# Constants, first inputs and waits at the stage boundaries of a five-stage fused kernel

### What does this kernel compute?

```python
# layer 0: attention over all rows of an image
theta, phi, g = conv1x1(x, w_theta), conv1x1(x, w_phi), conv1x1(x, w_g)   # 128 channels each, with biases
th, gg = theta.reshape(B, 8192, 64), g.reshape(B, 8192, 64)
attn = softmax(th @ phi.reshape(B, 8192, 64).transpose(0, 2, 1))
x = conv1x1((attn @ gg).reshape(B, 128, 64, 64), w_out) + x
# layer 1: attention in windows of 8 x 8 pixels, a depthwise 9 x 9 convolution of v, and an MLP
q, k, v = split(layernorm(x) @ qkv_w.T + qkv_b)            # 8 heads, per window
out = softmax(4 * q @ k.T + bias) @ v
out = (out + depthwise_conv_9x9(v) + gaze_b) @ proj_w.T + proj_b
x = x + out
x = x + gelu(layernorm(x) @ fc1_w.T + fc1_b) @ fc2_w.T + fc2_b
```

### Which lines change?

- Layer 0: the load of `wqk_sb` gets a semaphore of its own, and TensorE's first projection waits for that alone. The wait for the other five loads moves to the first projection of the values, the wait for `ident_bf` to its first use.
- The five constants and the first two input tiles of the window attention are loaded in layer 0, while its second image is computed.
- Window attention: TensorE no longer waits for the scaled query bias (`setup_done` 2), only for the two small memsets (`setup_done` 1). The wait for the last stores of the attention's output leaves the end of the block for VectorE's queue in the convolution.
- Convolution: only the two edges of `conv_v_ch` are cleared. `flip_sb` is loaded here and no longer in the turn.

```diff
 def nonlocal_part(...):
-            pe.wait_ge(weights_landed, 16 * LOADS)
-            pe.wait_ge(ident_ready, 1)
+            pe.wait_ge(wqk_landed, 16)
...
                 def project_values(c):
+                    if c == 0:
+                        pe.wait_ge(weights_landed, 16 * LOADS)
...
                 pe.wait_ge(y_ready, b * GROUPS + 1)
+                pe.wait_ge(ident_ready, 1)
                 shift_rows(b, 0)
...
         def _(sp):
...
+                else:
+                    for dst, src in constants:
+                        sp.dma_start(dst, src).then_inc(constants_landed, 16)
+                    sp.wait_ge(y_stored, 16 * (GROUPS + 1))
+                    for k in range(2):
+                        sp.dma_start(inputs[:, k], x1[0].rearrange("(k p) n -> p k n", p=P)[
+                            :, :, bass.ts(k, CHUNK)]).then_inc(inputs_landed[k], 16)
...
 def window_part(...):
         def _(sp):
-            for dst, src in ((vec_sb[:], vec), (qkvw_sb[:], qkvw.rearrange("(k p) o -> p k o", p=P)), (bv_sb[:], bv),
-                             (rpb_sb[:], rpb), (ident_sb[:], ident)):
-                sp.dma_start(dst, src).then_inc(weights_landed, 16)
...
-            load(0, 0, 0)
-            load(0, 1, 1)
             sp.wait_ge(band_zeroed, 1)
...
             for k in range(2):
                 sp.wait_ge(v_stored[k], 16 * 2 * (W // WS) * (TILES // 2) + 1)
-                sp.wait_ge(o_stored[k], 16 * (TILES // 2) + 1)
...
             pe.wait_ge(weights_landed, 16 * LOADS)
-            pe.wait_ge(setup_done, 2)
+            pe.wait_ge(setup_done, 1)
...
 def conv_part(...):
         def _(sp):
+            sp.dma_start(flip_sb[:], flip).then_inc(flip_landed, 16)
...
-            nc.gpsimd.memset(v_ch[:], 0.0).then_inc(padding_done, 1)
+            for edge in (slice(0, GK // 2), slice(GK // 2 - 1 + W, PADW)):
+                nc.gpsimd.memset(v_ch[:, :, :, :, :, edge].rearrange("p s k c b w -> p (s k c b) w"), 0.0).then_inc(
+                    padding_done, 1)
...
             split(0, 0)
             split(1, 1)
+            for k in range(2):
+                dve.wait_ge(o_stored[k], 16 * (B * CHUNKS // 2) + 1)
...
 def turn_part(...):
         def _(sp):
-            sp.dma_start(flip_sb[:], flip).then_inc(flip_landed, 16)
```

More of the change, by code:

```diff
@@ L72, in bank_before, with nonlocal_part @@
     return next(i for i in range(j - 1, j - TILES, -1) if SCORE_BANK[i % TILES] == SCORE_BANK[j])
-def nonlocal_part(nc, x, wqk, bqk, wg, wout, vec, ident, x1):
+def nonlocal_part(nc, x, wqk, bqk, wg, wout, vec, ident, x1, constants, constants_landed, inputs, inputs_landed):
     with ExitStack() as ctx:
@@ L116, in nonlocal_part @@
         p_high = probs[:].bitcast(BF16).rearrange("p b (c two) -> p b c two", two=2)[:, :, :, 1]
+        wqk_landed = sem("wqk_landed")
         weights_landed = sem("weights_landed")
@@ L149, in nonlocal_part @@
         y_stored = sem("y_stored")
-        LOADS = 6
+        LOADS = 5
         def step_rows(t, n, r, lo):
@@ L329, in _ @@
         def _(act):
-            for dst, src in ((wqk_sb[:], wqk.rearrange("(k p) o -> p k o", p=P)), (bqk_sb[:], bqk),
-                             (wg_sb[:], wg.rearrange("(k p) o -> p k o", p=P)), (wout_sb[:], wout),
+            act.dma_start(wqk_sb[:], wqk.rearrange("(k p) o -> p k o", p=P)).then_inc(wqk_landed, 16)
+            for dst, src in ((bqk_sb[:], bqk), (wg_sb[:], wg.rearrange("(k p) o -> p k o", p=P)), (wout_sb[:], wout),
                              (vec_sb[:], vec), (ident_sb[:], ident)):
@@ L608, in load_band, with window_part @@
                                  band_landed[s], 16)
-def window_part(nc, x1, qkvw, bv, rpb, vec, ident, v_sb, o_att, taps, band, band_landed):
+def window_part(nc, x1, constants, weights_landed, x_in, x_landed, v_sb, o_att, o_stored, taps, band, band_landed):
     with ExitStack() as ctx:
@@ L620, in window_part @@
         PAIRS = CHUNK // P
[L623 to L627, removed]
+        vec_sb, qkvw_sb, bv_sb, rpb_sb, ident_sb = constants
         mean_w = sb("mean_w", [P, P])
         eps = sb("eps", [P, 1])
-        x_in = sb("x_in", [P, 2, KT, CHUNK])
         xc = sb("xc", [P, KT, CHUNK])
@@ L659, in window_part @@
         ob = [bank("ob0"), bank("ob1")]
-        weights_landed = sem("weights_landed2")
         setup_done = sem("setup_done")
         band_zeroed = sem("band_zeroed")
-        x_landed = [sem("xin_landed0"), sem("xin_landed1")]
         mean_done = sem("mean_done")
@@ L690, in window_part @@
         v_stored = [sem("v_stored0"), sem("v_stored1")]
-        o_stored = [sem("o_stored0"), sem("o_stored1")]
         LOADS = 5
@@ L1112, in _, with conv_part @@
                 denominators(TILES - 1, p)
-def conv_part(nc, v_sb, taps, band, band_landed, gz):
+def conv_part(nc, v_sb, taps, band, band_landed, gz, o_stored, flip, flip_sb, flip_landed):
     with ExitStack() as ctx:
@@ L1160, in _ @@
                 pool.sem_inc(s, n)
-            nc.gpsimd.memset(v_ch[:], 0.0).then_inc(padding_done, 1)
+            for edge in (slice(0, GK // 2), slice(GK // 2 - 1 + W, PADW)):
+                nc.gpsimd.memset(v_ch[:, :, :, :, :, edge].rearrange("p s k c b w -> p (s k c b) w"), 0.0).then_inc(
+                    padding_done, 1)
         @block.scalar
         def _(act):
-            act.wait_ge(padding_done, 1)
+            act.wait_ge(padding_done, 2)
             with act.Fori(0, GROUPS8 // 2) as j:
@@ L1206, in collect @@
                 nc.vector.tensor_copy(gz[:, bass.ds(4 * n, 4)], conv[s][:]).then_inc(gz_copied, 1)
-            dve.wait_ge(padding_done, 1)
+            dve.wait_ge(padding_done, 2)
             split(0, 0)
             split(1, 1)
+            for k in range(2):
+                dve.wait_ge(o_stored[k], 16 * (B * CHUNKS // 2) + 1)
             with dve.Fori(0, GROUPS8 // 2 - 1) as j:
@@ L1216, in _, with turn_part @@
                 collect(GROUPS8 - 2 + s, s)
-def turn_part(nc, gz, o_att, flip, osum, mlp_loads, mlp_weights_landed):
+def turn_part(nc, gz, o_att, flip_sb, flip_landed, osum, mlp_loads, mlp_weights_landed):
     with ExitStack() as ctx:
-        flip_sb = ctx.enter_context(nc.sbuf_tensor("flip_sb", [P, P], F32))
         turned = [ctx.enter_context(nc.psum_tensor(f"turned{k}", [P, 4, KT, H], F32)) for k in range(4)]
-        flip_landed = ctx.enter_context(nc.semaphore("flip_landed"))
         o_landed = [ctx.enter_context(nc.semaphore(f"o_landed{b}")) for b in range(B)]
@@ L1526, in program, with sb @@
     x1 = nc.dram_tensor("x1_scratch", (B, C, PIX), F32).ap()
-    nonlocal_part(nc, x, wqk, bqk, wg, wout, vec, ident, x1)
     o_att = nc.dram_tensor("o_scratch", (B, CHUNKS, C, CHUNK), F32).ap()
     with ExitStack() as ctx:
+        flip_sb = ctx.enter_context(nc.sbuf_tensor("flip_sb", [P, P], F32))
+        flip_landed = ctx.enter_context(nc.semaphore("flip_landed"))
         band_landed = [ctx.enter_context(nc.semaphore(f"band_landed{k}")) for k in range(BANDS)]
-        with nc.sbuf_tensor("band", [P, BANDS, 2, RUN], F32) as band, nc.sbuf_tensor("v_sb", [P, W, C], F32) as v_sb:
-            window_part(nc, x1, qkvw, bv, rpb, vec, ident, v_sb, o_att, taps, band, band_landed)
+        constants_landed = ctx.enter_context(nc.semaphore("constants_landed"))
+        inputs_landed = [ctx.enter_context(nc.semaphore(f"inputs_landed{k}")) for k in range(2)]
+        o_stored = [ctx.enter_context(nc.semaphore(f"o_stored{k}")) for k in range(2)]
+        with ExitStack() as until_conv:
+            def sb(name, shape):
+                return until_conv.enter_context(nc.sbuf_tensor(name, shape, F32))
+            constants = (sb("vec_sb2", [P, NVEC]), sb("qkvw_sb", [P, KT, 3 * C]), sb("bv_sb", [P, P]),
+                         sb("rpb_sb", [P, NH * WS * WS]), sb("ident_sb2", [P, P]))
+            inputs = sb("inputs", [P, 2, KT, CHUNK])
+            nonlocal_part(nc, x, wqk, bqk, wg, wout, vec, ident, x1, tuple(
+                (dst[:], src) for dst, src in zip(constants, (vec, qkvw.rearrange("(k p) o -> p k o", p=P), bv, rpb,
+                                                              ident))),
+                          constants_landed, inputs, inputs_landed)
+            band = sb("band", [P, BANDS, 2, RUN])
+            v_sb = sb("v_sb", [P, W, C])
+            window_part(nc, x1, constants, constants_landed, inputs, inputs_landed, v_sb, o_att, o_stored, taps, band,
+                        band_landed)
             gz = ctx.enter_context(nc.sbuf_tensor("gz", [P, P, B * W], F32, side="right"))
-            conv_part(nc, v_sb, taps, band, band_landed, gz)
+            conv_part(nc, v_sb, taps, band, band_landed, gz, o_stored, flip, flip_sb, flip_landed)
         osum = ctx.enter_context(nc.sbuf_tensor("osum", [P, KT, B * PIX], F32))
@@ L1542, in program @@
         mlp_weights_landed = ctx.enter_context(nc.semaphore("mlp_weights_landed"))
-        turn_part(nc, gz, o_att, flip, osum, (
+        turn_part(nc, gz, o_att, flip_sb, flip_landed, osum, (
```

### What did one profiled run look like?

One profiled execution on the slowest core, in us unless ns is written; L12 is line 12 of the kernel. 1 busy time (PEld: TensorE's weight loads), 2 busy tenths in 40 slices (PEclk: granted clock), 3 DMA queues, 4 the chain that ended last, 5 costly groups with the idle time before them and its releaser, 6 DMA issues. The chain is left out here.

```text
span 3437.8 us, 94097 instructions
## 1 busy us (share of the span) xinstructions
PE 3290.3 (96%) x35520; PEld 2035.6 (59%) x35520; DVE 2265.0 (66%) x2934; ACT 1731.6 (50%) x2998; POOL 2147.9 (62%) x2377
## 2 busy tenths in 40 slices
PE   7999999999999899999999999969997988999999
PEld 4566666666666556666666666635555985444444
DVE  6788888788886578878878888647775444222221
ACT  7455555555555745555555555536664521233322
POOL 6799999999999679999999999943333000000000
PEclk9999999999999999999999999989998999999999
DMA  2000000000000100000000000032221770101010
GB/s 73 1 14 6 6 6 12 6 6 12 6 7 14 45 2 8 12 6 6 12 6 6 12 6 6 14 84 81 73 73 55 200 216 19 37 24 37 24 37 19
DMA packets 71865, 110.98 MB, mean 32 GB/s; under 512 B 6592, under 2 KB 41920, under 8 KB 71744
## 3 DMA queue, kind: packets, MB, share of 16 engines
q1 hardware_dynamic: 66272, 100.26, 9.8%
q10 hardware_dynamic: 5472, 9.13, 0.8%
HBM read 75.81 MB, written 25.17 MB: 29 GB/s over the span
## 5 line engine op out<-in xcount | busy, mean ns | idle before, releaser
L433 POOL TENSOR_TENSOR p_low<-probs 128x384 bf16<-128x384 f32 x2048 | 1871.5, 937 | 191.5 <-ACT probs L343 105.0
L343 ACT ACTIVATE probs<-sT 128x512 f32<-128x512 f32 x2048 | 1112.0, 595 | 899.4 <-PE sT L200 898.7
L490 DVE TENSOR_REDUCE chunk_max<-s_max 128x1 f32<-128x1024 f32 x960 | 1174.6, 1224 | 387.5 <-PE s_max L190 381.6
L213 PE MATMUL acc<-g_sb,probs 128*128 128x129 bf16 x8192 | 861.7, 221 | 5.0 <-POOL p_low L433 4.4
L215 PE MATMUL acc<-g_sb,p_low 128*128 128x65 bf16 x8192 | 832.4, 193 | 0.0
L213 PEld LDWEIGHTS acc<-g_sb,probs 128*128 128x128 bf16 x8192 | 738.9, 98 | 132.0 <-POOL p_low L433 13.3
L215 PEld LDWEIGHTS acc<-g_sb,p_low 128*128 128x128 bf16 x8192 | 728.6, 98 | 120.3 <-issue 0.5
L199 PE MATMUL sT<-q,kh 128*128 (+1 forms) x2048 | 779.2, 380 | 0.0
L200 PE MATMUL sT<-q,kl 128*128 (+1 forms) x2048 | 777.5, 380 | 0.0
L190 PE MATMUL s_max<-kh,q 128*128 128x512 bf16 x1920 | 574.9, 381 | 6.7 <-DVE chunk_max L490 6.7
L496 DVE TENSOR_TENSOR p_low<-probs 128x256 bf16<-128x256 f32 x1024 | 512.9, 501 | 61.9 <-ACT probs L343 61.7
(11 more groups left out here) (108 smaller groups left out, 2719.8 us busy)
## 6 DMA issues: line engine op xcount, KB each, us to landing
band<-in_taps SPq DMA_DIRECT2D x128, 225.0 KB
x_ring<-in_x SPq DMA_DIRECT2D x16, 512.0 KB, 3.7
x_res<-in_x SPq DMA_DIRECT2D x32, 256.0 KB, 2.8
x_scratch<-y SPq DMA_DIRECT2D x32, 256.0 KB, 2.2
window_x_in<-x_scratch SPq DMA_DIRECT2D x16, 512.0 KB, 3.7
v_sb<-window_vt SPq DMA_DIRECT2D x256, 32.0 KB
o_scratch<-window_o_sb ACTq DMA_DIRECT2D x16, 512.0 KB, 3.3
osum<-o_scratch SPq DMA_DIRECT2D x4, 2048.0 KB, 15.3
```

What stands on the lines that cost most here:

```text
L213: nc.tensor.matmul(out, p_high[:, u % 4, cols], g_sb[:, 2 * u + k, :], start=u == 0 and k == 0 and t % 2 == 0, stop=False, skip_group_chec ...
L343: nc.scalar.activation(probs[:, u % 4, k * GROUP:(k + 1) * GROUP], sT[:, SCORE_BANK[j]], ACT.Exp).then_inc(exped, 1)
L433: last = nc.gpsimd.tensor_tensor(p_low[:, u % 4, cols], probs[:, u % 4, cols], p_high[:, u % 4, cols], ALU.subtract)
L490: nc.vector.tensor_reduce(chunk_max[:, p:p + 1], s_max[:].rearrange("p h n -> p (h n)"), X, ALU.max).then_inc(pair_free, 1)
```

### How long did it take before?

| | |
|---|---|
| time, median of 3 runs | 3443.88 us (3443.71 to 3445.82) |
| the profiled execution's own time | 3439.56 us |
| its span | 3437.8 us |
| granted TensorE clock, mean | 0.983 of full speed |
| TensorE busy (matmul) | 3290.3 us, 96% of the span |
| VectorE busy | 2265.0 us, 66% |
| GpSimd busy | 2147.9 us, 62% |
| ScalarE busy | 1731.6 us, 50% |
| `wqk_sb` load, 256 KB, issue to landing | 3.6 us |
| `x_ring` load, 512 KB, median of 16 | 3.7 us |
| `flip_sb` load, 64 KB | 1.9 us |

### What did the forecast say?

Where the change acts, engines wait at stage boundaries; TensorE's throughput, though 96% busy, does not bind. Terms 4.3 + 11.6 + 4.2 + 0.4 = 20.5 us give 3423.4 us, range 3417 to 3431 us.

### Did it help?

Change in run time: -0.61%.

The changed kernel takes 3422.4 us (median of 5 runs, 3421.36 to 3425.14) against 3443.88 us (5 runs, 3437.48 to 3445.82): ratio 0.9939, 95% interval 0.9926 to 0.9952. That is 21.0 us by the ratio (0.0061 x 3443.88), and 16.5 to 25.5 us by the interval. Twelve further executions of the kernel before, taken with the experiments, had a median of 3440.55 us; against that the changed kernel, of which no run beside them is on record, is 18.2 us faster.

What follows compares the result with a forecast made beforehand.

Steps and rivals of the forecast that it cites:

- The boundary to the window attention: Layer 0 to windows: TensorE begins right after the small memset, about 2264.9 us and not 2276.50 us; 11.6 us earlier.
- everything loaded and one wait gone: Window attention's start: the forecast's joint reason why TensorE can begin right after the small memset, 11.6 us earlier.
- a scaling that misses its gap: Window attention's start: VectorE again stands until GpSimd's clear ends; only 3.9 of 11.6 us remain, time about 3431 us.
- The convolution's boundary: Windows to convolution: without the last-store wait the block ends about 2644.8 us, edges take about 0.5 us; 4.2 us gained.
- The turn: In the turn, one issue of a transfer is gained, about 0.4 us.
- The start: Layer 0's start: TensorE needs only its weights and x; first bias right behind the cast ending at 12.41 us, 4.3 us earlier.
- the condition at the forecast's head: All five stages: an earlier begin of a stage's first dependent work comes off the end, if what follows keeps its pace.
- The slower side: Layer 0: with tiles at other addresses its 2262 us could be 2% slower, about 3468 us; slower by over 0.2% given 0.02.

### Why was the prediction right?

The forecast was 20.5 us less; measured are 21.0 us (16.5 to 25.5). That the two lie within 1 us is in part luck, as executions of the kernel before alone lay between 3436.2 and 3445.8 us and the start was taken too high; that each of the four gains came at its place is not. **The main cause is the boundary between layer 0 and the window attention:** with its constants and first inputs loaded in layer 0, the stage's first score bias comes 34.3 us after its first memset in place of 45.8 us, 11.5 us earlier, and a kernel with these early loads alone took 3429.59 us against 3440.55 us, 11.0 us less (6.2 to 13.8 by the interval). Without them, the rest of the change made 10.9 us (7.2 to 15.5).

- **The boundary to the window attention, forecast 11.6 us: right.** The forecast said that TensorE would start right after the small memsets and that the tiny scaling of the query bias on VectorE would run in the gap before GpSimd's clear of `band`. It did: 0.16 us in place of 5.12 us, and TensorE started 0.28 us after the first memset, not 11.82 us. What mattered was the order of two instructions. Issued ahead of the 10.77 us clear, the scaling is free; issued into it, it stands until the clear ends, and VectorE's queue with it. The early constants and the early inputs were not tried apart, and no run moved the clear. The Trainium skill, page "SBUF — State Buffer", section "Who interferes with whom", says that VectorE and GpSimd share a pair of SBUF ports, that `tensor_scalar` can take it in its two-port modes, and that "Whoever issues first gets the shared pair for the whole instruction; the other **fully blocks** (not throttle)." The traces agree, with 0.16 us ahead of the clear and 5.12 and 5.67 us inside it; in which mode the scaling ran no trace shows.
- **The narrowed wait was no part of it.** The forecast gave the 11.6 us to "everything loaded and one wait gone" and didn't split them. With the early loads and the old wait TensorE started 0.36 us after the memset, with the narrowed wait 0.28 us, and the first score bias came 34.0 and 34.3 us after it. With late loads and the narrowed wait, TensorE started at 7.66 us but VectorE could take its result only at 11.75 us; that was worth 3.9 us, the same 3.9 us that the forecast gave for a scaling that misses its gap.
- **The convolution's boundary, forecast 4.2 us: right.** From the last store's issue to the first copy it is 1.41 us, before 5.47 us: 4.06 us, of which 2.44 us are the wait for the store and 1.62 us the shorter clear, as the edges alone showed (3.85 us).
- **The turn, forecast 0.4 us: right.** 14.77 us became 14.16 us; it waits for its other loads in both.
- **The start, forecast 4.3 us: right mechanism, wrong size.** The forecast put the first bias right behind the cast of the identity. It ran while the cast was still standing and ended with it, so ScalarE began 5.0 us earlier (12.47 for 17.49 us). But at the first maximum of layer 0 the lead was 3.4 us (85.47 for 88.84 us), and 2.4 us in another execution with the new start (86.48 us). The step that failed is the condition at the forecast's head, that what follows keeps its pace. With the new start TensorE finished the first projections early and stood idle for 3.43 us until the values were ready (1.90 us before). Behind that its granted clock between 20 and 25 us was 0.69, 0.68 and 0.50 in the three executions with the new start, where 0.50 is the lower of its two levels, 1.2 GHz. In the three with the old start it was 1.00, 2.4 GHz. The next four matmuls took 2.94 us for 1.98 us in the changed kernel, and up to VectorE's first partial maximum (24.81 for 28.45 us) the lead fell to 3.6 us. What was left at the first maximum stayed: layer 0 ended at 2263.55, 2263.59 and 2264.74 us with the new start, and at 2266.94 and 2267.12 us in two executions with the old one. All five had one slow group of rows, about 2 us longer, at the start of one of the two images (it is described at the end), and between them the lead is 3.1 us in the mean. A third execution with the old start, the kernel before, had none and ended layer 0 at 2264.68 us; with it the mean lead is 2.3 us. Whether the new start makes the slow group likelier (three of three, against two of three) is open. The windows of the two traces (columns: us, PE busy (x), PEld busy (x), DVE busy (x), ACT busy (x), POOL busy (x), PEclk, DMA share, GB/s), changed first:

```profile
15.00:20.00 5.00, 2.55 (x12) 1.90 (x10) 0.69 (x1) 4.87 (x13) 3.08 (x5) 1.00 0.36 105
20.00:25.00 5.00, 4.03 (x8) 1.41 (x9) 1.54 (x3) 4.89 (x15) 3.52 (x6) 0.69 0.00 0
```

```profile
15.00:20.00 5.00, 5.00 (x15) 3.63 (x15) 1.38 (x2) 2.48 (x7) 0.00 (x0) 1.00 0.00 0
20.00:25.00 5.00, 4.10 (x18) 3.04 (x16) 0.69 (x1) 4.87 (x13) 3.06 (x5) 1.00 0.36 105
```

The terms as measured make 3.1 + 11.5 + 4.1 + 0.6 = 19.3 us, or 18.5 us with 2.3 us for the start, inside the interval of the measured 21.0 us and next to the 18.2 us against the twelve further executions of the kernel before. The differences are not assigned: stretches that the change does not touch vary by as much from one execution to the next. The first score bias came 45.8 and 47.1 us after the first memset in two executions with the loads and the wait as before. The last store of the windows came 336.7 us after the first score bias in the changed kernel's trace and 333.4 to 334.0 us after it in five others. From the MLP's first memset to the end it was 570.2 to 570.5 us in four executions and 572.9 to 573.1 us in two.

- **The slower side did not come:** layer 0's tiles lie at other addresses, and its steady groups take the same time (65.17 us from one group's maximum to the next in both traces). With the tiles at the new addresses and the old start, the first maximum came at 88.84 us, as before.

### What carries over to other kernels?

At a boundary where all engines meet, load the next stage's constants and first inputs in the stage before: here it was worth 11.0 us alone, nearly twice the time from the stage's start to the last constant's landing (6.1 to 6.6 us), because the late landing also pushed a 0.16 us instruction of VectorE behind a 10.77 us clear on GpSimd. Look for such pairs in the timeline by their ends: a tiny instruction that lasts 5 us and ends with another engine's instruction probably waits for it, and the cure here was its place in time, not the waits of the engine that needs the result.

The start of this kernel still holds such a pair. The cast of the identity on VectorE, 128x128, takes 4.08 us in both kernels and ends at 12.41 us, just after GpSimd's clear of `kl` (5.41 to 12.33 us), and in the changed kernel the first bias ends with it. That the cast stands behind the clear is read from the ends alone; no run moved either.

An earlier start is worth what is left of it at the stage's end, so count leads stage by stage, in more than one execution.

### What did the runs show of the hardware beyond that?

**Two rhythms of the same loop.** In layer 0 VectorE subtracts one part of `p_low` (128x256) and GpSimd the rest in pieces of 128x384. In the first group of the kernel before, VectorE's subtraction took 0.41 to 0.50 us, and 26 of GpSimd's 58 took 1.08 us in place of 0.83 us. In the changed kernel GpSimd's took 0.82 to 0.83 us throughout, and VectorE's, but for the first three, 0.93 to 1.07 us; the group lasted 68.74 us in place of 66.65 us. The change is not needed for it: a kernel with the old start and only the clear of the convolution cut had the long group too (68.69 us), one with the old start and the early loads the short one (66.67 us). VectorE and GpSimd, before and then changed:

```profile
121.24 0.42 DVE L496 TENSOR_TENSOR p_low<-probs 128x256 bf16<-128x256 f32 x1
121.26 1.08 POOL L433 TENSOR_TENSOR p_low<-probs 128x384 bf16<-128x384 f32 x1
```

```profile
120.58 0.83 POOL L444 TENSOR_TENSOR p_low<-probs 128x384 bf16<-128x384 f32 x1
120.75 0.94 DVE L507 TENSOR_TENSOR p_low<-probs 128x256 bf16<-128x256 f32 x1
```

Whichever of the pair starts first keeps its own time, and the other is lengthened. In the first pair VectorE starts as GpSimd's previous piece ends, 0.02 us ahead of the next, and this next one takes 0.25 us longer. In the second VectorE starts 0.17 us into a piece of GpSimd's and takes 0.52 us longer. In both the lengthening is shorter than the overlap with the first (0.40 and 0.66 us). The slow group is the one in which VectorE comes second. The same section of the Trainium skill says that a VectorE instruction with two SBUF inputs contends with a GpSimd instruction that reads SBUF; both pairs agree. What sets the order in an execution was not tried.

**The clock after a wait is a matter of the execution.** The same matmuls behind the same awaited tile took 3.46 us at a granted clock of 0.57 in one execution and 1.98 us at 1.00 in another, each of a different kernel with this stretch in common. The page "TensorE: Matmul & The Clock Gate" of the Trainium skill, section "Part 1: The HAM clock gate", gives 1.2 GHz for an idle engine and 2.4 GHz for a busy one; a stretch at 1.00 is at the upper level throughout, one at 0.57 mostly at the lower. The one pair of traces lies 16.4 us apart and the medians 21.5 us; such falls and the two rhythms may both have a part in that, which was not tried.
